# A two-half vision-transformer tower on Trainium2: half 1's projection, normalising and routing queued ahead of the first expert slots

## The chip, the cores and the metric

One core of a Trainium2 chip runs the whole program. Its engines work side by side, each through a queue of its own in program order: TensorE (PE in the profile, with PEld for its weight loads), VectorE (DVE), ScalarE (ACT), GpSimd (POOL) and SyncE (SP, which issues most DMAs). They are ordered against one another by semaphores alone. The metric is the device time of one execution in microseconds, the median of several.

## The reference

64 images of 64x64 with 3 channels become 16 patches each, so 1024 tokens of width 128. Then one transformer layer, all in fp32:

```python
h = tok(x)                                   # patch embedding, 768 -> 128
h = h + attention(layernorm(h))              # 8 heads of 16, 16 tokens per image, projections Wq Wk Wv Wo
x2 = layernorm(h)
y  = layernorm(x2) * ln_g + ln_b             # the tower normalises twice
logits = y @ w_r.T + b_r                     # 8 experts
two best experts per token, softmax of their two logits as gates
mixed = sum over the two of gate * (gelu(y @ W1[e] + b1[e]) @ W2[e] + b2[e])     # 128 -> 512 -> 128
out = h + (x2 + mixed)
```

## The kernel before, in words

The tokens are split in two halves of 512 (32 images each, HG = 4 groups of 128 rows). Every stage takes `half` as its argument, and one function per engine lists the calls in the order in which that engine runs them. That list, written out by hand, is what sets the order of the work.

Before the experts, each half goes through patch embedding, normalising, Q, K and V, scores, softmax and the weighted sum. From there its path to the experts is: `attended(half)` on ScalarE copies the attention result out of PSUM (L603); `project(half)` on TensorE multiplies it by Wo (L409); `residual(half)` and `twice_normalised(half)` on VectorE add it to the residual stream, take the moments, and write the rows `n_sb` (L766 to L703); `router_rows(half)` on TensorE transposes those rows (L354, a helper that other transposes share); `to_router(half)` on ScalarE copies them out with ln_g and ln_b (L608); `router(half)` on TensorE makes the logits (L421); `choose(half)` on VectorE finds the two best experts and the counts (L788 to L803); `rank(half)` on TensorE ranks the tokens of each expert (L430, L432); `place(half)` on VectorE turns that into a destination row for each token and an expert for each tile (L810 to L826).

The experts then work on sorted tokens. `scatter(half)` on GpSimd issues 8 indirect DMAs (L311) that write each token's row twice into `sorted_x` in HBM, one place per chosen expert. SyncE's `load_slots(half)` waits for these and reads the sorted rows back in two DMAs: the first round of three tiles (L242), then the other twelve (L243). Each half is 15 tiles of 128 rows, each tile for one expert, in rounds of three; the 30 tiles run as one stream. For each round TensorE's `slots(r)` transposes three tiles (L458) and VectorE's `transposed(r)` copies them out with ln_g and ln_b (L858). For each tile VectorE's `fetch(n)` copies the tile's expert weights into a ring of six (L853), TensorE's `up(n)` does the first layer (L472), ScalarE applies gelu (four instructions at L629), TensorE's `down(n)` does the second layer (L482), and ScalarE copies the result out (L619). GpSimd writes each finished tile's rows to `pair_y` in HBM with one indirect DMA (L330). Its queue is in this order: scatter of half 0, `base(0)` (L319, an add), scatter of half 1, `base(1)`, then the 15 tile writes of half 0, then the 15 of half 1. After a half's 15 writes have landed, SyncE reads the pairs back, VectorE's `combine` (L886) adds them with their gates, and SyncE stores the output.

`pair_ids(half)` on VectorE (L834 to L837) reads the sorted rows once loaded and makes the row numbers for the tile writes; `once_normalised(half)` makes the rows that `base(half)` adds; `gates` and `bias2` handle the gate values and the second bias. Half 1's steps stand in the lists between the tile rounds of half 0.

Of the kernel before, what the change touches and what calls it, by code (L numbers as in the profile page):

```python
# [34 lines left out]
ROUND = 3  # L35
# [6 lines left out]
RING = 2 * ROUND  # L42
# [9 lines left out]
def vit_tower(nc, x_t, w_tok, w_attn, rows, cols, w_router, b_router, w1, b1, w2, b2, sorted_x, pair_y, out):  # L52
# [5 lines left out]
    with ExitStack() as ctx:  # L58
# [277 lines left out]
        def _(pe):  # L336
# [54 lines left out]
            def weighted(half):  # L391

                pe.wait_ge(s_pbd, sum(P_SHARE[:half + 1]))
                pe.wait_ge(s_pbda, IPG * (half + 1) - sum(P_SHARE[:half + 1]))
                pe.wait_ge(s_vp, half + 1)
                for j in range(HG):
                    for w in range(2):
                        for c in range(HEADS // 2):
                            strip = slice(2 * DH * c, 2 * DH * (c + 1))
                            last = nc.tensor.matmul(bank[5 + half][strip, j * P:(j + 1) * P], v_two[:, half, j, w, strip],  # L400
                                                    p_bd[:, half, j, 2 * c + w].rearrange("p i s -> p (i s)"),
                                                    start=(w == 0), stop=(w == 1))
                last.then_inc(s_pv, 1)

            def project(half):

                pe.wait_ge(s_at, half + 1)
                for j in range(HG):
                    last = nc.tensor.matmul(bank[(7, 0)[half]][:, j * D:(j + 1) * D], att_t[:, half, j * P:(j + 1) * P],  # L409
                                            wqkvo[:, 3], start=True, stop=True)  # L410
                last.then_inc(s_o, 1)

            def router_rows(half):

                pe.wait_ge(s_norm, HALVES + half + 1)
                transposes(bank[1 + half], rows_of(half), s_tr)

            def router(half):
                pe.wait_ge(s_hht, half + 1)
                for j in range(HG):  # L420
                    last = nc.tensor.matmul(bank[ROUTE_BANKS[half]][:, j * EXPERTS:(j + 1) * EXPERTS],  # L421
                                            hh_t[:, half, j * P:(j + 1) * P], wr_sb[:], start=True, stop=True)
                last.then_inc(s_lg, 1)

            def rank(half):


                pe.wait_ge(s_counts, half + 1)
                to = bank[ROUTE_BANKS[half]][:, 0:(HG + 1) * EXPERTS].rearrange("p (g e) -> p g e", e=EXPERTS)
                nc.tensor.matmul(to, below[:], both[:, half], start=True, stop=False)  # L430
                for j in range(1, HG + 1):
                    last = nc.tensor.matmul(to[:, j:HG + 1], ones[:], both[:, half, 0:HG + 1 - j], start=False, stop=(j == HG))  # L432
                last.then_inc(s_rank, 1)
# [17 lines left out]
            def slots(r):  # L451
                half, q = divmod(r, ROUNDS)
                pe.wait_ge(s_slots[half][min(q, 1)], 16)
                if r >= 2:

                    pe.wait_ge(s_slt, r - 1)
                for j in range(ROUND):
                    last = nc.tensor.transpose(bank[SLOT_BANKS[r % 2]][:, j * P:(j + 1) * P],  # L458
                                               slots_sb[:, half, q * ROUND + j, 0:D], ident[:])
                last.then_inc(s_st, 1)  # L460

            def up(n):

                r, b = divmod(n, ROUND)
                if b == 0:
                    pe.wait_ge(s_slt, r + 1)
                pe.wait_ge(s_wcopy, n + 1)
                if n >= 2:

                    pe.wait_ge(s_gelu, FC * (n - 1))  # L470
                for c in range(FC):
                    last = nc.tensor.matmul(bank[HID_BANKS[n % 2]][:, c * P:(c + 1) * P], wbuf[:, n % RING, c * P:(c + 1) * P],  # L472
                                            slots_t[:, r % 2, b * P:(b + 1) * P], start=True, stop=True)
                last.then_inc(s_hid, 1)

            def down(n):
                pe.wait_ge(s_gelu, FC * (n + 1))
                if n >= 2:

                    pe.wait_ge(s_yo, n - 1)  # L480
                for c in range(FC):
                    last = nc.tensor.matmul(bank[OUT_BANKS[n % 2]][:, 0:D], hid[:, n % 2, c],  # L482
                                            wbuf[:, n % RING, W2_AT + c * D:W2_AT + (c + 1) * D],
                                            start=(c == 0), stop=(c == FC - 1))
                last.then_inc(s_y, 1)

            def rows_of(half):
                return lambda j: n_sb[:, half * HG + j, 0:D]
# [35 lines left out]
            transposes(bank[4], weights_of(1), s_pT)  # L524
            rank(0)
            weighted(1)
            slots(0)
            project(1)
            up(0)
            for n in range(1, HALVES * TILES):  # L530
                if n % ROUND == ROUND - 1 and n + 1 < HALVES * TILES:
                    slots(n // ROUND + 1)
                up(n)
                down(n - 1)

                if n == ROUND - 1:
                    router_rows(1)
                if n == ROUND:
                    router(1)
                if n == 2 * ROUND - 1:  # L540
                    rank(1)
                if n == 4 * ROUND - 1:
                    transpose_gates()
                if n == 5 * ROUND - 1:
                    bias2()
# [3 lines left out]
        def _(act):  # L549
# [51 lines left out]
            def attended(half):  # L601
                act.wait_ge(s_pv, half + 1)
                nc.scalar.activation(att_t[:, half], bank[5 + half][:], ACT.Identity).then_inc(s_at, 1)  # L603

            def to_router(half):

                act.wait_ge(s_tr, HALVES + half + 1)
                nc.scalar.activation(hh_t[:, half], bank[1 + half][:], ACT.Identity, scale=cols_sb[:, 2:3],  # L608
                                     bias=cols_sb[:, 3:4]).then_inc(s_hht, 1)
# [12 lines left out]
            def expert_round(r, buf, first=False):  # L622

                for b in range(ROUND):
                    n = r * ROUND + b
                    par = (buf * ROUND + b) % 2
                    act.wait_ge(s_hid, n + 1)
                    for c in range(FC):
                        nc.scalar.activation(hid[:, par, c], bank[HID_BANKS[par]][:, c * P:(c + 1) * P],  # L629
                                             ACT.Gelu, bias=wbuf[:, buf * ROUND + b, B1_AT + c:B1_AT + c + 1]).then_inc(s_gelu, 1)  # L630
                    if not (first and b == 0):
                        copy_output(n - 1, 1 - par)
# [16 lines left out]
            exponentials(1)  # L649
            spread_weights(1)  # L650
            attended(1)
            expert_round(0, 0, first=True)
            to_router(1)
            expert_round(1, 1)
            expert_round(2, 0)
            gate_tanh(0)
# [12 lines left out]
        def _(dve):  # L669
# [91 lines left out]
            def residual(half):  # L761

                hs = slice(half * HG, (half + 1) * HG)
                dve.wait_ge(s_hbo, half + 1)
                dve.wait_ge(s_o, half + 1)
                link(nc.vector.tensor_tensor(h_sb[:, hs], bank[(7, 0)[half]][:].rearrange("p (g d) -> p g d", d=D),  # L766
                                             hbo_sb[:, hs], ALU.add))
                moments(h_sb, half)
# [79 lines left out]
            def fetch(n, b, first=False):  # L848

                if not first:  # L850
                    dve.wait_ge(s_y, n - RING + 1)
                e = dve.value_load(tile_row[:, bass.ds(n, 1)], min_val=0, max_val=EXPERTS - 1)
                nc.vector.tensor_copy(wbuf[:, b], experts[:, bass.ds(e * BUNDLE, BUNDLE)]).then_inc(s_wcopy, 1)  # L853
# [57 lines left out]
            dve.wait_ge(s_texp, 1)  # L911
            for n in range(RING):
                fetch(n, n, first=True)
            dve.wait_ge(s_cols, 16)
            transposed(0, 0)
            residual(1)
            twice_normalised(1)
            transposed(1, 1)
            pair_ids(0)
            once_normalised(1)  # L920
            for b in range(ROUND):
                fetch(RING + b, b)
            choose(1)
            transposed(2, 0)
            place(1)
            dve.wait_ge(s_texp, 2)
            fetch(RING + ROUND, ROUND)
            transposed(3, 1)
            for b in range(1, ROUND):
                fetch(RING + ROUND + b, ROUND + b)  # L930
            for b in range(ROUND):
                fetch(2 * RING + b, b)
            gates(0)
# [51 lines left out]
```

## Time and profile before

| | us |
|---|---|
| median of 3 runs (lowest, highest) | 150.78 (150.55, 152.15) |
| the profiled execution | 152.07 |
| its span, first to last instruction | 150.0 |
| TensorE busy (share of the span) | 102.8 (69%) |
| VectorE | 79.3 (53%) |
| ScalarE | 62.6 (42%) |
| GpSimd | 60.2 (40%) |
| chain that ended last, share of GpSimd | 33% |
| mean granted TensorE clock | 0.884 of full |

The busy share is an average over stages with different limits: the kernel starts with loads and patch embedding, goes through attention of both halves until about 62 us, waits for the sorted rows of half 0 until about 70 us, and runs the expert tiles from there to 138 us. The share of an engine in the chain that ended last tells more: it is the share of the span in which that engine's own work is what the end waited for. The profiled execution took 152.07 us, of which 2.07 lie outside its span, and it is 1.29 above the median of the runs.

### The profile page before, as it was taken

The page shows a single profiled execution, that of the slowest core. Times are in us where ns is not written, and L with a number is a line of the kernel's source. Part 1 is how long each engine was busy: PE and PEld are TensorE (multiplying, and loading weights), DVE is VectorE, ACT ScalarE, POOL GpSimd, SP SyncE. Part 2 cuts the span into 40 slices and gives each one's busy share as a digit, 9 for nine tenths or more (in the row PEclk, how much of TensorE's full clock was granted, in tenths as well). Part 3 has the DMA queues.
Part 4 walks back from the last instruction along what each step waited for, and adds up shares of the span by engine and source line. Part 5 has one row for each costly group of instructions (what it writes and reads, how often), then busy time and mean ns, then how long its engine had stood idle before and what let it go on. Part 6 is the DMA issues. An engine that isn't in the chain of part 4 may idle for free.

```text
span 150.0 us, 2825 instructions
## 1 busy us (share of the span) xinstructions
PE 102.8 (69%) x966; PEld 94.1 (63%) x966; DVE 79.3 (53%) x269; ACT 62.6 (42%) x189; POOL 60.2 (40%) x72
## 2 busy tenths in 40 slices
PE   0699975934763604402999999995899999998000
PEld 0589953714642505302989999994499999997000
DVE  0000889578689776400689679760345545560032
ACT  2100018346512194500167667662366676675000
POOL 8800330000000017880000038787787877877500
PEclk9999999999997555555699999999999999999955
DMA  4999999995000001116300001118411125111153
GB/s 126 337 367 355 243 152 210 382 369 196 4 0 4 0 0 36 53 53 167 101 7 0 0 0 53 60 36 221 135 57 52 35 64 175 45 52 52 52 166 114
DMA packets 18412, 17.00 MB, mean 113 GB/s; under 512 B 3168, under 2 KB 14592, under 8 KB 18400
## 3 DMA queue, kind: packets, MB, share of 16 engines
q1 hardware_dynamic: 16352, 13.60, 32.7%
q0 software_dynamic: 1472, 3.03, 6.0%
q10 hardware_dynamic: 576, 0.21, 0.5%
q8 instruction: 7, 0.11, 0.4%
q14 instruction: 5, 0.04, 0.1%
HBM read 11.28 MB, written 5.55 MB: 112 GB/s over the span
## 4 chain that ended last, share of the span: by engine, by line
issue 34%; POOL 33%; PE 15%; DMA 10%; DVE 2%; ACT 2%; SPq 1%; POOLq 1%; DVEq 0%
POOL pair_y L330 20%; POOL sorted_x L311 11%; PE bank L347 4%; PE bank L472 4%; DMA x_sb<-in_x_t 4%; PE bank L482 3%; DMA x_sb<-sorted_x 2%; POOL hbo_sb L302 2%; ACT hid L629 2%; DMA sorted_x<-n_sb,dest 2%; DMA pair_y<-v_sb,ids 1%; DMA v_sb<-pair_y 1%; DVE hbo_sb L886 1%; PE bank L409 1%; PE bank L458 1%
## 5 line engine op out<-in xcount | busy, mean ns | idle before, releaser
L629 ACT ACTIVATE hid<-bank,wbuf 128x128 f32<-128x128 f32 x120 | 34.1, 369 | 33.1 <-PE bank L472 33.0
L311 POOL DMA_INDIRECT sorted_x<-n_sb,dest x16 | 17.3, 1082 | 58.6 <-DVE dest L821 33.5
L330 POOL DMA_INDIRECT pair_y<-v_sb,ids x30 | 31.7, 1056 | 9.0 <-issue 7.5
L472 PE MATMUL bank<-slots_t,wbuf 128*128 128x128 f32 x240 | 32.5, 280 | 0.7 <-DVE slots_t L858 0.7
L482 PE MATMUL bank<-wbuf,hid 128*128 128x128 f32 x240 | 31.9, 276 | 0.7 <-ACT hid L629 0.7
L472 PEld LDWEIGHTS bank<-slots_t,wbuf 128*128 128x128 f32 x240 | 29.8, 196 | 1.8 <-DVE slots_t L858 1.8
L482 PEld LDWEIGHTS bank<-wbuf,hid 128*128 128x128 f32 x240 | 29.2, 192 | 1.1 <-ACT hid L629 1.1
L853 DVE COPY wbuf<-experts 128x1028 f32 x30 | 21.2, 709 | 12.6 <-PE bank L482 9.0
L347 PE MATMUL bank<-wtok_sb,x_sb 128*128 128x128 f32 x96 | 14.9, 326 | 5.2 <-DMA x_sb<-in_x_t 5.2
L347 PEld LDWEIGHTS bank<-wtok_sb,x_sb 128*128 128x128 f32 x96 | 14.1, 237 | 5.8 <-DMA x_sb<-in_x_t 5.3
L858 DVE TENSOR_SCALAR slots_t<-bank,cols_sb 128x384 f32<-128x384 f32 x10 | 6.7, 674 | 12.4 <-PE bank L458 12.4
L458 PE MATMUL bank<-ident,x_sb 128*128 128x128 f32 x30 | 5.4, 291 | 10.5 <-DMA x_sb<-sorted_x 10.5
L458 PEld LDWEIGHTS bank<-ident,x_sb 128*128 128x128 f32 x30 | 3.7, 149 | 11.2 <-DMA x_sb<-sorted_x 11.2
L886 DVE SCALAR_TENSOR_TENSOR hbo_sb<-v_sb,gate,hbo_sb 128x128 f32<-128x128 f32 x16 | 4.6, 346 | 11.2 <-DMA v_sb<-pair_y 11.1
L400 PE MATMUL bank<-spread,v_two 128*32 128x128 f32 x128 | 5.6, 347 | 6.8 <-issue 4.8
L619 ACT ACTIVATE v_sb<-bank 128x128 f32 (+1 forms) x30 | 8.8, 292 | 1.3 <-PE bank L482 1.3
L400 PEld LDWEIGHTS bank<-spread,v_two 128*32 128x32 f32 x128 | 4.9, 141 | 7.0 <-issue 4.8
L729 DVE TENSOR_TENSOR h_sb<-bank,rows_sb 128x512 f32<-128x512 f32 x2 | 1.4, 692 | 14.2 <-PE bank L347 14.2
L562 ACT ACTIVATE y_t<-bank 128x512 f32<-128x512 f32 x2 | 1.2, 597 | 16.6 <-PE bank L354 16.6
L598 ACT ACTIVATE spread<-pt_sb,mask 128x512 f32<-128x512 f32 x11 | 7.0, 710 | 2.8 <-DVE pt_sb L755 2.7
L302 POOL TENSOR_TENSOR hbo_sb<-h_sb,rows_sb 128x512 f32<-128x512 f32 x2 | 2.5, 1270 | 12.8 <-DVE h_sb L729 12.8
L380 PE MATMUL bank<-spread,k_two 128*32 128x128 f32 x128 | 3.9, 274 | 1.9 <-DVE spread L710 1.9
(112 smaller groups left out, 112.2 us busy)
## 6 DMA issues: line engine op xcount, KB each, us to landing
experts<-in_w SPq DMA_DIRECT2D x16, 256.0 KB, 5.5
x_sb<-in_x_t SPq DMA_DIRECT2D x7, 384.0 KB, 7.5
sorted_x<-zeros SPq DMA_DIRECT2D x2, 975.0 KB, 15.5
x_sb<-sorted_x SPq DMA_DIRECT2D x2, 780.0 KB, 5.3
v_sb<-pair_y SPq DMA_DIRECT2D x8, 128.0 KB, 2.5
out_tokens<-hbo_sb SPq DMA_DIRECT2D x8, 64.0 KB, 1.7
pair_y<-v_sb,ids POOLq DMA_INDIRECT x30
x_sb<-sorted_x SPq DMA_DIRECT2D x2, 195.0 KB, 2.7
```

The costliest lines, as they stand in the source:

```text
L311: pool.indirect_dma_start(out=sorted_x[half], out_offset=bass.IndirectOffsetOnAxis(ap=dest[:, half, k, j:j + 1], axis=0), in_=n_sb[:, half ...
L330: pool.indirect_dma_start(out=pair_y[half], out_offset=bass.IndirectOffsetOnAxis(ap=ids[:, half, t:t + 1], axis=0), in_=y_sb[:, half, t], ...
L347: last = nc.tensor.matmul(bank[half][:, j * D:(j + 1) * D], patches_sb[:, g, c], wtok_sb[:, c], start=(c == 0), stop=(c == KC - 1))
L400: last = nc.tensor.matmul(bank[5 + half][strip, j * P:(j + 1) * P], v_two[:, half, j, w, strip], p_bd[:, half, j, 2 * c + w].rearrange("p ...
L458: last = nc.tensor.transpose(bank[SLOT_BANKS[r % 2]][:, j * P:(j + 1) * P], slots_sb[:, half, q * ROUND + j, 0:D], ident[:])
L472: last = nc.tensor.matmul(bank[HID_BANKS[n % 2]][:, c * P:(c + 1) * P], wbuf[:, n % RING, c * P:(c + 1) * P], slots_t[:, r % 2, b * P:(b + ...
L482: last = nc.tensor.matmul(bank[OUT_BANKS[n % 2]][:, 0:D], hid[:, n % 2, c], wbuf[:, n % RING, W2_AT + c * D:W2_AT + (c + 1) * D], start=(c ...
L598: nc.scalar.activation(spread_out(half, i), pt_sb[:, half], ACT.Copy, scale=mask16[:, i:i + 1]).then_inc(s_pbda, 1)
L619: nc.scalar.activation(y_rows[:, bass.ds(n * D, D)], bank[OUT_BANKS[par]][:, 0:D], ACT.Copy).then_inc(s_yo, 1)
L629: nc.scalar.activation(hid[:, par, c], bank[HID_BANKS[par]][:, c * P:(c + 1) * P], ACT.Gelu, bias=wbuf[:, buf * ROUND + b, B1_AT + c:B1_AT ...
L853: nc.vector.tensor_copy(wbuf[:, b], experts[:, bass.ds(e * BUNDLE, BUNDLE)]).then_inc(s_wcopy, 1)
L858: nc.vector.tensor_scalar(slots_t[:, buf], bank[SLOT_BANKS[buf]][:, 0:ROUND * P], cols_sb[:, 2:3], cols_sb[:, 3:4], ALU.mult, ALU.add).the ...
```

## The change

No instruction is added or removed on any engine. Half 1's steps move in three queues:

- TensorE: `project(1)` and `router_rows(1)` now stand before `slots(0)`, and `router(1)` right after it. Before, `project(1)` stood after `slots(0)`, `router_rows(1)` after tile n = 2 of the loop and `router(1)` after n = 3. `rank(1)` moves from n = 5 to n = 1, between `up(1)` and `down(0)`.
- ScalarE: `to_router(1)` moves from behind the first expert round to before it.
- VectorE: `residual(1)` and `twice_normalised(1)` now stand before `transposed(0, 0)`, and `choose(1)` and `place(1)` right behind it, ahead of `transposed(1, 1)`. Before, `choose(1)` stood behind three fetches and `place(1)` behind `transposed(2, 0)`. The fetches of tiles 9 to 11 are now together ahead of `transposed(3, 1)`.

GpSimd's and SyncE's lists are unchanged.

```diff
@@ TensorE
             weighted(1)
+            project(1)
+            router_rows(1)
             slots(0)
-            project(1)
+            router(1)
             up(0)
             for n in range(1, HALVES * TILES):
                 if n % ROUND == ROUND - 1 and n + 1 < HALVES * TILES:
                     slots(n // ROUND + 1)
                 up(n)
+                if n == 1:
+                    rank(1)
                 down(n - 1)
-                if n == ROUND - 1:
-                    router_rows(1)
-                if n == ROUND:
-                    router(1)
-                if n == 2 * ROUND - 1:
-                    rank(1)
@@ ScalarE
             attended(1)
+            to_router(1)
             expert_round(0, 0, first=True)
-            to_router(1)
@@ VectorE
                 fetch(n, n, first=True)
+            residual(1)
+            twice_normalised(1)
             dve.wait_ge(s_cols, 16)
             transposed(0, 0)
-            residual(1)
-            twice_normalised(1)
+            choose(1)
+            place(1)
             transposed(1, 1)
             pair_ids(0)
             once_normalised(1)
             for b in range(ROUND):
                 fetch(RING + b, b)
-            choose(1)
             transposed(2, 0)
-            place(1)
             dve.wait_ge(s_texp, 2)
-            fetch(RING + ROUND, ROUND)
+            for b in range(ROUND):
+                fetch(RING + ROUND + b, ROUND + b)
             transposed(3, 1)
-            for b in range(1, ROUND):
-                fetch(RING + ROUND + b, ROUND + b)
```

## Rows read from the trace of the kernel before

**Rows 1.** The page: granted TensorE clock in tenths, 40 slices of 3.75 us.

```profile
PEclk9999999999997555555699999999999999999955
```

**Rows 2.** The chain that ended last: start us, us, what.

```profile
88.50 0.97 POOL sorted_x L311
...
100.84 1.39 POOL pair_y L330
...
140.39 2.23 DMA pair_y<-v_sb,ids
```

**Rows 3.** Timeline, 57 to 78 us: start us, us, engine, line, operation [idle before].

```profile
57.38 4.42 DVE L853 COPY wbuf<-experts 128x1028 f32 x6 [1.26 <-issue]
...
61.83 0.60 ACT L603 ACTIVATE q_t<-bank 128x512 f32<-128x512 f32 x1 [3.80 <-PE bank L400]
62.44 1.28 ACT L629 ACT_TABLE_LOAD   x1
...
70.44 0.90 PE L458 MATMUL bank<-ident,x_sb 128*128 128x128 f32 x3 [8.66 <-DMA x_sb<-sorted_x]
...
71.13 1.91 PE L409 MATMUL bank<-wqkvo,q_t 128*128 128x128 f32 x8
...
72.84 2.58 PE L472 MATMUL bank<-slots_t,wbuf 128*128 128x128 f32 x16
73.15 0.69 DVE L766 TENSOR_TENSOR h_sb<-bank,hbo_sb 128x512 f32<-128x512 f32 x1 [1.03 <-PE bank L409]
...
74.56 2.17 ACT L629 ACTIVATE hid<-bank,wbuf 128x128 f32<-128x128 f32 x8 [10.83 <-PE bank L472]
...
75.75 1.16 PE L482 MATMUL bank<-wbuf,hid 128*128 128x128 f32 x8 [0.34 <-ACT hid L629]
...
77.21 1.11 DVE L703 TENSOR_SCALAR n_sb<-h_sb,mv,rstd 128x128 f32<-128x128 f32 x4
```

**Rows 4.** TensorE's timeline at the low clock: transposes and a router.

```profile
48.14 1.87 PE L421 MATMUL bank<-wr_sb,y_t 128*128 128x8 f32 x8 [0.87 <-ACT y_t L608]
...
51.24 1.12 PE L354 MATMUL bank<-ident,e_sb 128*128 128x128 f32 x4 [1.23 <-DVE e_sb L749]
```

**Rows 5.** Timeline, half 1's routing before, 79 to 89 us.

```profile
79.50 0.78 ACT L608 ACTIVATE y_t<-bank,cols_sb 128x512 f32<-128x512 f32 x1
...
82.62 0.18 DVE L788 TENSOR_TENSOR lg<-bank,br_sb 128x32 f32<-128x32 f32 x1
...
84.33 0.19 DVE L803 TENSOR_TENSOR both<-oh 128x32 bf16<-128x32 f32 x1
...
86.18 0.19 DVE L810 TENSOR_TENSOR more<-bank,full 128x32 f32<-128x32 f32 x1 [1.07 <-PE bank L432]
...
88.04 0.17 DVE L821 CAST dest<-dest_f 128x8 int32<-128x8 f32 x1
...
88.74 0.17 DVE L826 TENSOR_SCALAR tile_expert<-tile_f 128x15 int32<-128x15 f32 x1
```

**Rows 6.** TensorE's weight loads in the timeline: tile 3, and tile 4's first pass.

```profile
79.19 0.97 PEld L472 LDWEIGHTS bank<-slots_t,wbuf 128*128 128x128 f32 x8
...
80.08 0.97 PEld L482 LDWEIGHTS bank<-wbuf,hid 128*128 128x128 f32 x8
...
81.87 0.97 PEld L472 LDWEIGHTS bank<-slots_t,wbuf 128*128 128x128 f32 x8
```

**Rows 7.** TensorE's timeline where half 1's tiles begin.

```profile
103.55 0.55 PE L458 MATMUL bank<-ident,x_sb 128*128 128x128 f32 x3 [1.86 <-DMA x_sb<-sorted_x]
...
105.82 1.98 PE L447 MATMUL bank<-b_blk,g_t 32*128 32x512 f32 x4
108.48 1.16 PE L472 MATMUL bank<-slots_t,wbuf 128*128 128x128 f32 x8 [0.69 <-DVE slots_t L858]
```

**Rows 8.** Timeline: ScalarE's copy of the last tile.

```profile
138.39 0.28 ACT L619 ACTIVATE v_sb<-bank 128x128 f32<-128x128 f32 x1 [1.08 <-PE bank L482]
```

**Rows 9.** One stretch: PE, PEld, DVE, ACT, POOL busy; granted clock, DMA share, GB/s.

```profile
74.00:75.00 1.00, 1.00 (x10) 1.00 (x10) 0.96 (x7) 0.44 (x2) 0.00 (x0) 0.93 0.03 8
```

## The prediction, made before the changed kernel was run

> **What bounds the kernel now.** First the page's row of the granted clock: half clock from slice 13 to slice 18 (48.75 to 71.25 us), full clock from slice 20 on until the tail, so the tile stream runs at full clock [rows 1]. Then the chain of waits that ended last. From 88.50 us to the end of the tile stream it is GpSimd and nothing else: eight scatters of half 1, an add, then thirty tile writes, the last issued at 140.39 [rows 2]. From the first write at 100.84 to the last there are 29 steps, so one every (140.39 - 100.84) / 29 = 1.364 us. The tile stream itself is just faster: ScalarE's copy of the last tile is done at 138.39 + 0.28 = 138.67 [rows 8], 1.72 us before GpSimd gets to write it. So two chains end close together, and whatever frees GpSimd alone is worth at most 1.7 us; the rest must come out of the tile stream on TensorE.
>
> Next I looked at what the tile stream waits for. TensorE stops once in it for long: at the beginning of half 1's tiles. The transposes at 103.55 come after 1.86 us idle, in wait for the sorted rows of half 1. After the second bias, 105.82 + 1.98 = 107.80, it waits again until 108.48, 0.7 us, because VectorE's copy of the slots stood behind a step that waits for the later load [rows 7]. Together 2.6 us, and both go back to the time at which half 1's scatter began.
>
> Last, what TensorE, VectorE and ScalarE do before the stream: from 62.4 (the attention result copied out, then a table load) to 70.44 all three have nothing to do; they wait for the scatter and the loads of half 0 [rows 3]. `project(1)` could have run from 62.5, but stood behind `slots(0)`.
>
> **The change, on the path to the first tile.** No work is added, so this is times and orders. Half 1's path, worked out with the rows' durations:
> - `project(1)` starts at 61.83 + 0.60 = 62.43, takes 1.91 at the low clock (it ran there in the row as well): 64.4. VectorE is free since 57.38 + 4.42 = 61.80.
> - `residual(1)` to the rows of `twice_normalised(1)`: from 73.15 to 77.21 + 1.11 = 78.32 in the row, 5.17 us. So 64.4 + 0.1 + 5.17 = 69.7. All of this lies under the wait for half 0's rows and costs nothing [rows 3]. GpSimd's scatter descriptors until 66.4 are beside it; the small operations of this step I cost at nothing there.
> - `router_rows(1)` on TensorE: four transposes, 1.12 at the low clock [rows 4]: 69.8 to 70.9. The sorted rows come at 70.44, so `slots(0)` is now 0.5 late: 70.9 to 71.8 [rows 3].
> - `to_router(1)` on ScalarE takes 0.78 [rows 5], from 70.95 to 71.75, beside `slots(0)`. The table load of 1.28, which stood behind `attended(1)`, now comes behind this copy, to 73.0; the first gelu needs it at about 74.6, so that covers it. Without the cover it would cost its 1.28.
> - `router(1)` at 71.85: eight passes at the low clock took 1.87 [rows 4]: 73.7. It takes the place of `project(1)` (71.34 to 72.84 before [rows 3]). `up(0)` starts at 73.7 in place of 72.84, 0.9 late.
>
> **The clock.** Before, TensorE was at half clock, 1.2 GHz, until 74 us and at full clock, 2.4 GHz, from then on (0.93 is the mean of the microsecond from 74 [rows 9]; the slices before are at half [rows 1]), after working without a gap since 70.44 [rows 3]. `up(0)` and `up(1)` ran mostly at the low clock: 16 passes in 2.58, and the first gelu began at 74.56. Two bounds for the changed kernel: `up(0)` all at full clock takes 0.89 (gelu from 74.65), or all at half clock 1.7 (gelu from 75.5). I take the first, since TensorE now works without a gap from 69.8 on, earlier than before. Then the first gelu starts as before (74.6) and `down(0)` is ready for it at 75.8, as in the row at 75.75.
>
> Here a page speaks against me. The Trainium skill, page "TensorE: Matmul & The Clock Gate", section "Part 4: PE-mode transpose", says that transposes do not count as work towards the full clock in the way that matmuls do. Seven transposes now stand at the head of this stretch and a router of 8 columns behind them; by that rule the clock comes later than I take it, which is rival B. The trace before cannot tell, because the projection stood right behind three transposes.
>
> **The change, in the first rounds.** `choose(1)` starts at 73.8 and takes 84.33 + 0.19 - 82.62 = 1.90 [rows 5]: 75.7. `rank(1)` on TensorE waits for it behind `up(1)` (ends 75.5): 75.75 to 76.05. `down(0)`, queued behind, starts 0.3 late. `place(1)` takes 88.04 + 0.17 - 86.18 = 2.03 to the destinations and 88.74 + 0.17 - 86.18 = 2.73 in all [rows 5]: destinations at 78.1, done at 78.8. `transposed(1, 1)` is queued behind: 0.7 more, 79.5. TensorE comes to `up(3)` after `down(0)`, `slots(1)`, `up(2)`, `down(1)`: 76.05 + 3 x 0.89 + 0.33 = 79.1, and so waits 0.4 for VectorE. Its weight loads for `up(3)` start at about 79.45, in place of 79.19 [rows 6].
>
> From there the stream only gains. Between tile 3 and tile 4 lay 81.87 - 79.19 = 2.68, three passes at 0.89 (80.08 - 79.19 for one) [rows 6]; the third was `router(1)`, now gone: -0.9, and the stream is 0.65 early. `rank(1)` at tile 5 is gone: -0.2. VectorE is not behind with its fetches any more when it comes to the gates (-0.1 to -0.2 on TensorE). So 1.0 early at tile 12.
>
> **Half 1's scatter.** GpSimd started it 88.50 - 88.21 = 0.29 behind the destinations [rows 2, 5]. Now: 78.1 + 0.3 = 78.4, which is 10.1 earlier. Its whole queue moves with it: first tile write at 100.84 - 10.1 = 90.7, and if nothing else held it, the last at 140.39 - 10.1 = 130.3 [rows 2]. The sorted rows of half 1 came 103.55 - 88.50 = 15.05 behind the first scatter [rows 2, 7]: now at 93.5, and the rest of them some 4 later, while TensorE wants them at 103.55 - 1.9 - 1.0 = 100.6. Both waits, 2.6 us together, disappear. What is late next is the stream itself, TensorE pass behind pass.
>
> VectorE's copies of weights now fall beside these scatters; they did so before too, and a descriptor step then took up to 1.4 in place of 0.96. GpSimd has 4.8 us in hand (130.3 against the 135.1 below), so a few such steps cost nothing. SyncE's order is unchanged: it only issues half 1's two loads 10 us earlier, into a time when the queues carry nothing large.
>
> **The end.** Stream: 1.0 + 2.6 = 3.6 early: last copy done at 138.67 - 3.6 = 135.1. Does GpSimd catch up by then? Tile t is copied at about 77.3 + 1.99 t (first at 77.3, last at 135.1), GpSimd could write it at 90.7 + 1.364 t; the lines cross at t = 21. From there it waits for each tile, and its last write starts 0.2 behind the copy, 135.3, in place of 140.39 [rows 2]. The tail behind it (landing, reading back, combining, storing) is unchanged, 150.0 - 140.39 = 9.6. So the gain is 5.1 us: span 144.9, this execution 152.07 - 5.1 = 147.0, and against the median of the runs 150.78 - 5.1 = **145.7**.
>
> **The rivals.**
> - B, the clock comes late. `router(1)`, `up(0)` and `up(1)` run at the low clock: the first gelu at 75.5, `up(1)` ends 77.1, `rank(1)` 77.4, `place(1)` done at 80.2, `up(3)` at 80.9, 1.4 later than I have it. The scatter still starts 8.7 early and hides. Gain 3.7, median 147.1. For it: short work and transposes in this stretch, and the page's rule. Against: the unbroken work.
> - C, GpSimd stays the bound. Then the gain is that of its start, limited by the stream: it would need each of 38 steps 0.13 longer (4.8 us in hand / 38) through VectorE's copies falling beside them, 1.5 in place of 1.364. Time: one or two us above the forecast, 147. For it: steps of 1.39 and 1.42 beside VectorE's large copies. Against: the same copies stood beside the same steps before, and the mean was 1.364.
> - D, slower: the low clock holds into the tile stream. A tile costs two passes of 0.89 at full clock and twice that at half, so each tile at the low clock adds 1.8 us, and from the third on the gain of 5.1 is gone; with six tiles the median is 150.8 - 5.1 + 10.7 = 156.4. For it: at 48 us a router and transposes with idle stretches between them ran at half clock. Against: before, the clock was up 3.6 us after TensorE began and never fell in the 64 us of the stream [rows 1].
> - E, the change does nothing that shows: only if the two long chains end where they did. That needs the scatter of half 1 not to start earlier, which would take `choose(1)` waiting for something not moved; I find none.
>
> **How the numbers follow.** Forecast 0.63, B 0.19, C 0.09, D 0.04, E 0.05. The forecast's own range is 144.7 to 146.7: the runs before differ by 1.6 among themselves, and the steps have some 0.5 either way. Below it, 143.9 allows some 1 us more if the clock is up before `router(1)` (its passes then take 0.9 in place of 1.87), with part of that scatter. B and C reach up to 148.0 with the same scatter. So 143.9 to 148.0. A difference of 1% is what a measurement of this kernel can tell from no change: faster than 149.3 holds the forecast, B, C: 0.92; within 1% E and the near part of D: 0.05; slower the rest of D: 0.03.
>
> **What the profile after would show.** Right: the chain that ended last goes through TensorE's passes and ScalarE, not through 38 GpSimd steps; GpSimd's first scatter of half 1 near 78.4 and a gap in its row between writes after 120; no wait on TensorE for sorted rows of half 1; `up(0)` near 73.7; `up(3)` with a wait for VectorE; last tile copy near 135.1; full clock from about 74. Wrong: a clock of 0.50 beyond 75, GpSimd without gaps to the end, `router_rows(1)` starting after 70.5 with `slots(0)` behind it, or a table load behind the first `up`.

## The result, and the profile after

The changed kernel took 148.67 us (median; 148.21 to 148.97) against 151.47 us for the kernel before, run beside it; the ratio is 0.9855, 95% interval 0.982 to 0.9891. Ratios leave out slow executions (here the 154.86 us of the kernel before); the profiled executions of e4 and e12 below were slow ones, 1.7% and 3.0% above the fastest of theirs. So the change is worth 1.1 to 1.8%, where 5.1 us (3.4%) had been forecast: the direction was right and the size was not, and 148.67 lies above the range, which ended at 148.0. The profiled execution has a span of 147.2 us, 2.8 less than before.

The page of the kernel after: busy tenths and the granted clock in 40 slices of 3.68 us, then the chain that ended last, by engine.

```profile
POOL 8800330000000007873001888878778778755500
PEclk9999999999997555555556999999999999999965
...
PE 61%; DVE 19%; DMA 7%; issue 5%; ACT 4%; SPq 1%; POOL 1%; DVEq 0%; POOLq 0%; ACTq 0%
```

GpSimd has gone from 33% of the chain to 1%, and TensorE from 15% to 61%: the bound moved as forecast. But the row of the clock has two slices more at half than before [rows 1], and they lie where the tile stream begins.

Timeline of the kernel after around that point, the rows that answer to [rows 3 to 6]; lines of the program are two less than before.

```profile
62.32 2.07 PE L409 MATMUL bank<-wqkvo,q_t 128*128 128x128 f32 x8 [0.71 <-ACT q_t L601]
...
64.50 0.69 DVE L764 TENSOR_TENSOR h_sb<-bank,hbo_sb 128x512 f32<-128x512 f32 x1 [2.86 <-PE bank L409]
...
66.29 1.27 POOL L319 TENSOR_TENSOR hbo_sb<-h_sb,z_sb 128x512 f32<-128x512 f32 x1
66.55 1.05 DVE L771 TENSOR_SCALAR var<-mv 128x4 f32<-128x4 f32 x1
...
70.61 1.11 PE L354 MATMUL bank<-ident,n_sb 128*128 128x128 f32 x4 [6.21 <-DVE n_sb L701]
...
71.51 0.85 PE L458 MATMUL bank<-ident,x_sb 128*128 128x128 f32 x3
...
72.59 1.88 PE L421 MATMUL bank<-wr_sb,y_t 128*128 128x8 f32 x8 [0.23 <-ACT y_t L606]
...
74.32 3.76 PE L472 MATMUL bank<-slots_t,wbuf 128*128 128x128 f32 x16
...
76.41 1.14 ACT L627 ACTIVATE hid<-bank,wbuf 128x128 f32<-128x128 f32 x4 [2.57 <-PE bank L472]
...
78.06 1.99 PE L482 MATMUL bank<-wbuf,hid 128*128 128x128 f32 x8
...
80.55 0.98 POOL L311 DMA_INDIRECT sorted_x<-n_sb,dest  x1 [12.99 <-DVE dest L819]
```

The reader is to see three things. The projection runs at 62.3, under the wait, as meant. VectorE's L771, four elements long, takes 1.05 us in place of 0.17 and ends with GpSimd's add: 66.55 + 1.05 = 67.60, 66.29 + 1.27 = 67.56. And the sixteen up passes take 3.76 us in place of 2.58, the eight down passes 1.99 in place of 1.16: half clock. In stretches of 1 us (the columns of [rows 9]):

```profile
78.00:79.00 1.00, 1.00 (x10) 1.00 (x9) 0.66 (x4) 0.88 (x4) 0.00 (x0) 0.50 0.00 0
79.00:80.00 1.00, 1.00 (x7) 1.00 (x6) 0.86 (x5) 0.26 (x2) 0.00 (x0) 0.57 0.00 0
80.00:81.00 1.00, 1.00 (x11) 1.00 (x10) 0.91 (x6) 0.28 (x1) 0.45 (x1) 1.00 0.00 0
```

The full clock came at 79.9 us, after TensorE had worked since 70.61 with one gap of 0.23 us; before, at 74.1. The end of the stream in the kernel after, ScalarE's last copy and GpSimd's last writes, which answer to [rows 2, 8]:

```profile
134.46 0.96 POOL L330 DMA_INDIRECT pair_y<-v_sb,ids  x1 [0.83 <-ACT v_sb L617]
136.25 0.96 POOL L330 DMA_INDIRECT pair_y<-v_sb,ids  x1 [0.83 <-ACT v_sb L617]
137.05 0.28 ACT L617 ACTIVATE v_sb<-bank 128x128 f32<-128x128 f32 x1 [1.08 <-PE bank L482]
137.60 0.96 POOL L330 DMA_INDIRECT pair_y<-v_sb,ids  x1 [0.40 <-ACT v_sb L617]
```

GpSimd now waits for ScalarE, some 0.8 us before each of the late writes but the last, and the last one starts 0.27 behind the copy. The two waits of [rows 7] are gone. The stream itself is only 1.34 us earlier than before (137.33 against 138.67), not 3.6.

### The profile page after: what moved, and what is told of

It reads as the page before. It is cut to its first block, busy times and chain, and to the rows that moved or that the text cites. A ratio compares the mean times of both kernels' runs of the same rounds, so it can differ in the third digit from the quotient of the medians.

```text
span 147.2 us, 2825 instructions
## 1 busy us (share of the span) xinstructions
PE 105.5 (72%) x966; PEld 96.6 (66%) x966; DVE 82.0 (56%) x269; ACT 62.8 (43%) x189; POOL 63.0 (43%) x72
## 4 chain that ended last, share of the span: by engine, by line
PE 61%; DVE 19%; DMA 7%; issue 5%; ACT 4%; SPq 1%; POOL 1%; DVEq 0%; POOLq 0%; ACTq 0%
PE bank L472 20%; PE bank L482 18%; PE bank L347 8%; PE bank L400 4%; DMA x_sb<-in_x_t 4%; PE bank L409 2%; PE bank L458 2%; DVE st L679 2%; PE bank L354 2%; DVE n_sb L701 2%; DMA pair_y<-v_sb,ids 2%; DMA v_sb<-pair_y 1%; DVE spread L756 1%; DVE spread L708 1%; PE bank L380 1%
## 5 line engine op out<-in xcount | busy, mean ns | idle before, releaser
L311 POOL DMA_INDIRECT sorted_x<-n_sb,dest x16 | 19.1, 1192 | 50.8 <-DVE dest L819 46.5
L330 POOL DMA_INDIRECT pair_y<-v_sb,ids x30 | 32.7, 1089 | 11.4 <-issue 6.0
L472 PE MATMUL bank<-slots_t,wbuf 128*128 128x128 f32 x240 | 33.6, 286 | 0.0
L482 PE MATMUL bank<-wbuf,hid 128*128 128x128 f32 x240 | 32.7, 281 | 0.3 <-ACT hid L627 0.3
L851 DVE COPY wbuf<-experts 128x1028 f32 x30 | 22.8, 767 | 16.8 <-PE bank L482 13.9
L472 PEld LDWEIGHTS bank<-slots_t,wbuf 128*128 128x128 f32 x240 | 30.8, 201 | 0.9 <-issue 0.8
L347 PE MATMUL bank<-wtok_sb,x_sb 128*128 128x128 f32 x96 | 14.0, 314 | 6.0 <-DMA x_sb<-in_x_t 5.9
L354 PE MATMUL bank<-ident,n_sb 128*128 128x128 f32 x16 | 3.5, 357 | 8.4 <-DVE n_sb L701 8.4
L354 PEld LDWEIGHTS bank<-ident,n_sb 128*128 128x128 f32 x16 | 2.3, 179 | 9.1 <-DVE n_sb L701 6.5
L606 ACT ACTIVATE y_t<-bank,cols_sb 128x512 f32<-128x512 f32 x2 | 1.6, 778 | 13.5 <-PE bank L354 13.5
```

The source lines that it names most:

```text
L311: pool.indirect_dma_start(out=sorted_x[half], out_offset=bass.IndirectOffsetOnAxis(ap=dest[:, half, k, j:j + 1], axis=0), in_=n_sb[:, half ...
L330: pool.indirect_dma_start(out=pair_y[half], out_offset=bass.IndirectOffsetOnAxis(ap=ids[:, half, t:t + 1], axis=0), in_=y_sb[:, half, t], ...
L347: last = nc.tensor.matmul(bank[half][:, j * D:(j + 1) * D], patches_sb[:, g, c], wtok_sb[:, c], start=(c == 0), stop=(c == KC - 1))
L354: last = nc.tensor.transpose(to[:, j * P:(j + 1) * P], src(j), ident[:])
```

## The experiments

The loads at the start vary from execution to execution, and move everything behind them: half 0's first scatter began at 53.98 to 56.91 us. So the traces are compared by distances in us from that scatter. The clock's moments ("up": from half to full, "down": back to half) are read from stretches of 0.5 us. Each row is one execution.

| trace | clock up | first gelu | half 1's scatter | last copy | end of span |
|---|---|---|---|---|---|
| before | 18.4 | 18.84 | 32.77 | 82.95 | 94.28 |
| forecast | before 18.9 | 18.9 | 22.7 | 79.4 | 89.2 |
| after | 24.3 | 20.84 | 24.98 | 81.76 | 91.63 |
| after again (e5) | 21.8 | 20.85 | 24.68 | 81.28 | 91.18 |
| four fillers (e1) | 11.0, down 17.8, up 21.2 | 19.28 | 23.40 | 80.01 | 89.93 |
| before with fillers (e2) | 8.0, down 14.8, up 18.2 | 18.44 | 32.37 | 83.85 | 93.86 |
| router late (e3) | 24.5 | 19.76 | 25.87 | 82.47 | 92.35 |
| add late (e4) | 21.6 | 19.96 | 24.09 | 81.43 | 91.29 |
| six fillers (e6) | 11.5, stays | 18.77 | 22.37 | 78.86 | 88.71 |
| five fillers, add late (e7) | 11.3, stays | 17.79 | 21.37 | 78.18 | 88.06 |
| normalising alone (e8) | 21.6 | 18.45 | 33.37 | 83.32 | 94.60 |
| transposes as fillers (e9) | 10.9, down 14.4, up 24.6 | 20.86 | 25.00 | 82.37 | 92.20 |
| short fillers (e10) | 24.1 | 20.86 | 24.99 | 81.67 | 91.52 |
| dummy projection (e11) | 18.1 | 18.82 | 32.75 | 82.73 | 94.07 |
| e7, slots' copy first (e12) | 11.4, down 42.2, up 45.6 | 17.87 | 23.48 | 81.50 | 91.38 |

**First question: is it the clock, or the chain of waits?** Theory: the late clock ate the gain. Rival: the loss lies in the chain and in GpSimd's steps. Experiment e1 gives TensorE work for nothing in its idle time (the edit is written out here; in the runs it is a small helper):

```diff
             project(1)
+            for _ in range(4):
+                nc.tensor.matmul(bank[3][:], wqkvo[:, 0], y_t[:, 0], start=True, stop=True)
             router_rows(1)
```

> The changed kernel with four matmuls of 512 columns, whose result is overwritten, put on TensorE between half 1's projection and the transposes of its rows, where TensorE was idle from 64.4 to 70.6 us. Theory (the late clock ate the gain: half clock until 79.9 us): the clock is up before the transposes at 70.6, router, two up passes and one down run at full clock and are done 3 to 4 us earlier, the stream starts that much earlier, the scatter of half 1 starts near 77.3 in place of 80.55; last tile copy near 134, about 145.3 us in all. Rival (the loss lies in the wait chain and in GpSimd's steps, not in the clock): no change, 148 to 149. If the clock does not rise the fillers end near 72.5 and it is 2 us slower.

Measured: 146.04 us against 152.49 of before beside it, ratio 0.957 (0.9499 to 0.9642). The clock came up at 66.6, but did not hold, as stretches of e1 show:

```profile
72.00:73.00 1.00, 0.77 (x7) 0.77 (x7) 0.48 (x1) 0.98 (x2) 0.00 (x0) 1.00 0.44 104
73.00:74.00 1.00, 1.00 (x8) 1.00 (x8) 0.60 (x6) 0.48 (x1) 0.00 (x0) 0.73 0.07 16
76.00:77.00 1.00, 1.00 (x10) 0.94 (x10) 0.19 (x1) 0.44 (x3) 0.00 (x0) 0.56 0.02 8
```

It fell at 73.5, after the fillers had ended at 69.07 and TensorE had idled for 1.6 us, transposed, idled 0.5 and run the router. The router ran at full clock (1.06 us) and the first up pass in part; about half of what the theory asked for. The last copy came 1.75 us earlier than in the kernel after, and the time was 146.04 where the theory said 145.3 and the rival 148 to 149. The rival falls.

The same in the kernel before, six matmuls ahead of `slots(0)` (e2):

> The kernel before with six such matmuls between the weighted sum of half 1 and the first slots, where TensorE was idle from 61.8 to 70.4 us. Theory: slots, projection and first up pass run at full clock, half 1's chain and scatter start 1.5 to 2 us earlier (88.5 to about 86.7), and since GpSimd is the bound from there on, the end comes 1.5 to 2 us earlier: ratio to before 0.987 to 0.990. Rival (clock not the matter): ratio 1.00.

Measured: ratio 0.9878 (0.9785 to 0.9972), in the range, but the trace does not bear the reason out. The clock fell again at 70.7, as the first slots came, half 1's scatter was 0.4 us earlier, not 1.5 to 2, and the end 0.4. The clock also fell in mid-stream, to half from 108.2 to 111.6 us, and the last copy came 0.9 us later than in the kernel before (83.85 against 82.95); that cost nothing, since GpSimd's last write, at 140.13, was still behind it (139.69). Whether more than that 0.4 is real stays open.

**Second question: what held the clock down?** Experiment e3 moves the router one place:

```diff
             slots(0)
-            router(1)
             up(0)
+            router(1)
```

> The changed kernel with half 1's router behind the first tile's up pass in place of before it. If the router's eight short passes hold the clock down: it rises 3 to 4 us after the up pass begins (near 77 us in place of 79.9), the first gelu comes near 75 in place of 76.4, and the time is about 1.5 us shorter, 147. Rival (the transposes at the head, or the phase of the clock, hold it down, not the router): the clock rises no earlier than 79, the router's result is 2 us later for the choice of experts, scatter of half 1 at 82, time 148.5 to 149.5.

Measured: 150.07 us, ratio 0.9859 (0.9783 to 0.9935), as with the change itself, and the clock 24.5 us behind the first scatter. That is on the rival's side: the clock rose at 78.8 and not near 77, and the time did not fall to 147. (Not all of the rival's numbers came: half 1's scatter was 0.9 us later, not 2, and the median 0.6 above its range.) But the router now stood between `up(0)` and `up(1)`, so it was out of the head and still in the stretch; the experiment could not acquit it.

Experiment e8 makes only one part of the change, on the kernel before: `project(1)` ahead of `slots(0)`, `residual(1)` and `twice_normalised(1)` ahead of `transposed(0, 0)`; all else keeps its place.

> One part of the change alone, on the kernel before: projection, residual and the second normalising of half 1 ahead of the first slots; the transposes, router, ranking, choice and placing of half 1 stay between the tile rounds. The first up pass starts near 72.1 in place of 72.84, half 1's scatter still starts near 88 since its ranking keeps its place behind tile 5, and GpSimd bounds the end: ratio to before 0.993 to 1.00. If it were the early projection that brings the gain and not the early scatter, the ratio would be 0.985 as with the whole change.

Measured: 152.47 against 151.68, ratio 1.0069 (1.0019 to 1.0119), outside the expected 0.993 to 1.00. Half 1's ranking kept its place, its scatter started 0.6 us later by the traces (33.37 against 32.77), and nothing was gained; so the gain of the whole change needs the early scatter and does not come from the early projection. Alone, the early projection costs 0.7%, which I had not expected to show. Its trace, in which nothing else differs at the head of the stream, has the clock up 3.2 us later than before, with no router ahead of the first tiles. The head does differ in two things at once: the projection's passes are gone from it, and TensorE waits there for VectorE's copy of the slots.

Experiment e11 adds to e8 a copy of the projection's eight passes, for nothing, where they had stood:

```diff
             project(1)
             slots(0)
+            for j in range(HG):
+                nc.tensor.matmul(bank[3][:, j * D:(j + 1) * D], y_t[:, 0, j * P:(j + 1) * P], wqkvo[:, 3], start=True, stop=True)
             up(0)
```

> The kernel with the early projection and normalising alone, and the projection's eight passes of 128 columns repeated for nothing behind the first slots, where they stood before the change. If it was the loss of these passes at the head of the stream that made the clock late, it rises near 74 again as in the kernel before (77.1 without them), and the first gelu comes at about the same distance from the first scatter as in the kernel before, 18.8 us. If not, it rises near 77 and the first gelu is 0.9 us later than that, 19.8.

Measured: the clock up 18.1 us behind the first scatter (18.4 before, 21.6 in e8), the first gelu at 18.82 (18.84 before). TensorE in e11 and, in the second fence, in e8:

```profile
69.45 0.90 PE L458 MATMUL bank<-ident,x_sb 128*128 128x128 f32 x3 [6.19 <-DMA x_sb<-sorted_x]
70.14 1.92 PE L497 MATMUL bank<-wqkvo,y_t 128*128 128x128 f32 x8
71.85 2.26 PE L472 MATMUL bank<-slots_t,wbuf 128*128 128x128 f32 x16
```

```profile
70.09 0.90 PE L458 MATMUL bank<-ident,x_sb 128*128 128x128 f32 x3 [5.77 <-DMA x_sb<-sorted_x]
...
71.83 3.79 PE L472 MATMUL bank<-slots_t,wbuf 128*128 128x128 f32 x16 [0.84 <-DVE slots_t L858]
```

So the projection behind the first slots was no dead weight there: it filled the 0.84 us in which TensorE waits for VectorE's copy of the slots, and with its passes the clock was up for most of the up passes. Its time (ratio 0.9956, 0.9835 to 1.0076) is too loose to say more.

This is strong, not final. Each moment of the clock is from one execution, and e5 below shows it 2.5 us apart in two executions of one kernel. The mean granted clocks of whole executions point the same way but weakly: 0.860 over the ten of e8 against 0.871 over the thirteen of the kernel before beside them. And the profiled execution of the kernel before, with 0.884, is as high as any of the 27 of that kernel run beside the experiments (0.846 to 0.884), so the clock that the prediction started from may have been an early one. Nor do e8 and e11 part the missing passes from the wait of 0.84 us; in the kernel after, the wait is 0.23 us and the clock is late all the same.

Two experiments fill the idle time of the changed kernel with the suspects themselves. First 20 transposes (e9):

> The changed kernel with 20 extra transposes (0.28 us each at the low clock, result overwritten) in TensorE's idle time ahead of half 1's own, in place of the four wide matmuls. If transposes do not count as work for the clock, it stays at half through them and rises no earlier than in the changed kernel (77.7 to 79.9 us). If they count as matmuls do, it rises before 70 as with the wide fillers (66.5 to 68.4).

Then twelve matmuls of 8 columns, the router's form (e10):

> The same place filled with twelve extra matmuls of 8 columns, like the router's (24 passes, 0.23 us each at the low clock). If short passes do not count as work for the clock, it stays at half beyond 77; if they do, it rises before 70.

Stretches of e9, then of e10:

```profile
66.00:67.00 1.00, 1.00 (x7) 1.00 (x6) 0.93 (x8) 0.00 (x0) 0.97 (x2) 0.53 0.23 75
67.00:68.00 1.00, 1.00 (x10) 0.87 (x8) 1.00 (x1) 0.00 (x0) 1.00 (x1) 1.00 0.20 67
...
70.00:71.00 1.00, 0.00 (x0) 0.00 (x0) 1.00 (x4) 0.00 (x0) 0.00 (x0) 0.68 0.98 278
...
80.00:81.00 1.00, 1.00 (x8) 1.00 (x8) 0.90 (x6) 0.28 (x1) 0.00 (x1) 0.70 0.00 0
```

```profile
62.00:68.00 6.00, 5.74 (x28) 5.64 (x27) 4.63 (x20) 0.00 (x0) 3.36 (x4) 0.50 0.24 61
77.00:78.00 1.00, 1.00 (x7) 1.00 (x6) 0.83 (x6) 0.69 (x3) 0.00 (x0) 0.50 0.00 0
78.00:79.00 1.00, 1.00 (x11) 1.00 (x11) 0.90 (x6) 0.28 (x1) 0.03 (x1) 0.96 0.00 0
```

Behind the same projection, transposes brought the clock up at 66.9 (the sequel: TensorE idle from 68.1, the clock down at 70.4, up again only at 80.6). Short passes kept TensorE busy for 5.7 of 6 us, and it stayed at half clock all through. Times: ratios 0.9851 (0.9763 to 0.9939) and 0.9737 (0.9641 to 0.9833), both from few executions; neither differs clearly from the change itself.

**Third question: does the clock hold if TensorE never idles, and what is it worth?** Experiment e5 is the changed kernel again as an anchor; e6 has six fillers in place of e1's four.

> The changed kernel as it is, as the anchor for the three beside it. If the late clock belongs to its order of work, the clock rises again 8 to 10 us after the transposes of half 1's rows begin (79.85 against 70.61 in the first trace); if it is a matter of chance, it rises somewhere else, and the first gelu comes at a different distance. Time 148 to 149, ratio 0.98.

> The changed kernel with six fillers in place of four, so that TensorE has no idle time left before half 1's transposes (four ended at 69.07 and left 1.6 us; the clock fell again at 73.4 and was back at 76.6). Theory (idle time ahead of the transposes and the router is what lets the clock fall): it stays up through the first tiles, both up passes take 0.9 each in place of 3.47 together, and the time is 1.2 to 1.6 us below that with four fillers, about 144.6. Rival (transposes and short passes let it fall whatever stands before): it falls again near 73 to 75 and the time is as with four, 145.5 to 146.5.

Measured: e5 149.22 us, ratio 0.9888 (0.9784 to 0.9991); e6 146.4 us, ratio 0.9641 (0.956 to 0.9722). The two intervals do not overlap, so the fillers' gain on the change is clear of the noise. TensorE's timeline of e6:

```profile
65.51 6.75 PE L496 MATMUL bank<-y_t,wqkvo 128*128 128x512 f32 x12
...
72.10 0.60 PE L354 MATMUL bank<-ident,n_sb 128*128 128x128 f32 x4
72.53 0.49 PE L458 MATMUL bank<-ident,x_sb 128*128 128x128 f32 x3
...
73.56 1.06 PE L421 MATMUL bank<-wr_sb,y_t 128*128 128x8 f32 x8 [0.54 <-ACT y_t L612]
74.48 2.03 PE L472 MATMUL bank<-slots_t,wbuf 128*128 128x128 f32 x16
```

The clock came up at 68.4 and stayed. Router 1.06 in place of 1.87, up passes 2.03 in place of 3.48 in e5, and the last copy 2.4 us earlier than in e5. Against e1 the end comes 1.2 us earlier by the traces, as the theory had it, but the medians do not show it (146.4 and 146.04, beside different runs of the kernel before): the clock held, which the rival denied, while the time is the rival's 145.5 to 146.5 and not 144.6. In e5 the clock came up 21.8 behind the first scatter and not 24.3: its moment varies by 2.5 us for one and the same kernel. In neither trace was it up before the first gelu.

**The shared port.** Experiment e4 moves GpSimd's add:

```diff
             scatter(0)
-            base(0)
             scatter(1)
+            base(0)
             base(1)
```

> The changed kernel with GpSimd's add for half 0 moved behind the scatter of half 1. In the changed kernel VectorE's first small tensor-scalar of half 1's second normalising took 1.05 us in place of 0.17, ending with GpSimd's add (66.29 to 67.56). Theory of the shared port: it takes 0.17 again and half 1's rows are done near 69.7 in place of 70.56, slots start with the rows at about 70.9 and the time is up to 0.9 us shorter, about 148. Rival (the duration has another cause, or the clock rises at the same moment and takes the gain back): no difference over 0.3 us.

Measured: 148.23 us, ratio 0.9697 (0.9605 to 0.9788), the theory's "about 148". From its trace (150.2 us) only distances are read. L771 took 0.17 us, the first gelu came 0.89 us earlier than in e5, at 19.96. But in this trace the last copy came no earlier (81.43 and 81.28): the two adds, now together, stood beside VectorE's fetches. VectorE, GpSimd and TensorE in e4:

```profile
92.70 5.09 DVE L851 COPY wbuf<-experts 128x1028 f32 x3
...
93.38 2.50 POOL L319 TENSOR_TENSOR hbo_sb<-h_sb,z_sb 128x512 f32<-128x512 f32 x2
...
99.77 0.28 PE L439 MATMUL bank<-ident,G 128*32 128x128 f32 x1 [0.27 <-DVE G L844]
100.36 1.16 PE L472 MATMUL bank<-slots_t,wbuf 128*128 128x128 f32 x8 [0.31 <-DVE slots_t L856]
```

Three fetches of 0.70 took 5.09, the gates came late and TensorE waited twice. These two waits took back 0.58 of the 0.89 us won at the head. Whether the version as a whole gains is not settled: the trace says no, the ratio says yes (its interval lies below that of the change itself, 0.982 to 0.9891, though it overlaps that of e5).

**Together.** Experiments e7 (five fillers, add late) and e12 (e7 with `transposed(1, 1)` ahead of `place(1)`):

> Five fillers and GpSimd's add for half 0 behind half 1's scatter, to see whether the two fit together. Half 1's rows are ready 0.9 us earlier (near 69.7), the transposes end near 70.5 as half 0's sorted rows land, the first up pass starts near 71.9 in place of 73.1 with four fillers. Time 0.8 to 1.2 us below the six fillers alone if the clock holds in both; no more than 0.3 below it if the landing of half 0's rows is the next bound.

> The five fillers and the late add, and VectorE's copy of the second round's slots ahead of the placing of half 1. TensorE's wait for that copy at tile 3 (0.38 us) goes; half 1's scatter starts about 1.5 us later (22.9 us behind the first scatter in place of 21.4), which GpSimd can bear if it still waits for ScalarE's copies in the last writes. Time 0.3 to 0.4 us below the version without it, ratio to before 0.957 to 0.961; if GpSimd becomes the bound again, the same or slower.

Measured: e7 146.19 us, ratio 0.9613 (0.9513 to 0.9714), a first gelu at 17.79 and an end 0.65 us ahead of e6, where 0.8 to 1.2 had been expected; the medians of the two are 0.2 apart and not to be told from one another. e12 146.74, ratio 0.9622 (0.9537 to 0.9708): TensorE's wait for VectorE's copy at tile 3 is gone, but no gain is shown. In its profiled execution (149.73 us, 3 above the median of the version) TensorE waited in mid-stream:

```profile
96.86 0.28 PE L439 MATMUL bank<-ident,G 128*32 128x128 f32 x1 [0.71 <-DVE G L850]
97.82 0.28 PE L439 MATMUL bank<-ident,G 128*32 128x128 f32 x1 [0.68 <-DVE G L850]
98.41 1.86 PE L472 MATMUL bank<-slots_t,wbuf 128*128 128x128 f32 x8 [0.30 <-DVE slots_t L862]
100.06 1.91 PE L482 MATMUL bank<-wbuf,hid 128*128 128x128 f32 x8
101.77 1.21 PE L472 MATMUL bank<-slots_t,wbuf 128*128 128x128 f32 x8
```

After three waits of 0.71, 0.68 and 0.30 us the clock was at half from 98.7 to 102.1, in the middle of the stream, and a tile's two layers took 1.9 us each. That the waits brought it down is not shown: it is one trace. The versions with wide fillers on the change (e1, e6, e7, e12) beat both kernels; e6 is the simplest in which the clock held.

## Why the prediction was wrong, point by point

- **What bounds the kernel.** Right. GpSimd from 88.5 on, the stream 1.7 us behind it, two waits of 2.6 us on TensorE. e8 shows it from the other side: with the scatter left in its place, nothing is gained. One slip of reading: "`up(0)` and `up(1)` ran mostly at the low clock" is not so; the full clock came 1.3 us into their 2.58 us, and most of the sixteen passes ran at full.
- **Half 1's path under the wait.** Right in its order, mis-sized in one term: "the small operations of this step I cost at nothing there", beside GpSimd. One of them cost 0.88 us; half 1's rows were ready at 70.56 in place of 69.7, and the router began 0.9 us late (its own sign of being wrong, `router_rows(1)` after 70.5, came: 70.61). e4 takes the add away and the 0.88 goes. The table load, as forecast, was covered (72.56 to 73.84, the first gelu at 76.41). The prediction looked only at what GpSimd's scatters meet, and `base(0)`, which follows them in the same queue, now met VectorE; before, VectorE had idled through it. The Trainium skill, page "SBUF — State Buffer", section "SBUF: two separate sides", says that VectorE in a two-port mode and GpSimd lock one another out of a shared pair of ports for whole instructions; the trace agrees, 1.05 us against 0.17, ending with the add. That L771 runs in such a mode is not shown by any trace.
- **The clock.** This is the step that failed: "I take the first, since TensorE now works without a gap from 69.8 on". It came at 79.9 (77.8 in e5), not before 74.6. Even its other bound, `up(0)` at half clock, was short: 1.8 us from `up(0)` to the first gelu, where 2.09 were measured. Both ups and the first down ran at half clock: 1.1 us more to the first gelu, 2.2 to the end of `down(0)`. With the 0.9 of the port, `slots(1)` was 3.1 us later than forecast (24.3 against 21.2 behind the first scatter); some 0.5 came back because `up(3)` no longer waited for VectorE, and the last copy was 2.4 late, 1.9 in e5. In e6, where the clock is held up, the stream is 0.5 ahead of the forecast. So the clock is shown as the cause: holding it up is worth 2.4 us at the last copy and 2.8 us of the median (e5 to e6). Some 0.8 of that is the router at full clock (1.06 in place of 1.87), which the forecast had not counted on.
- **Why it came late.** This is argued, from single traces. The trace before had the likely answer in a place that I read as cost alone: `project(1)` between `slots(0)` and `up(0)`. In e8 its passes are taken from there and the clock is late; in e11 like ones are put there and it comes 3.5 us earlier, at the place it had before. In the changed kernel the short passes of the router stand there instead, and in e10 24 passes like these left the clock at half. The rule that I weighed, that transposes do not count as matmuls do (the Trainium skill, page "TensorE: Matmul & The Clock Gate", section "Part 4: PE-mode transpose"), is not borne out by these traces: in e9 the clock came up during transposes behind the projection, and in e5, idle behind the same projection, it did not (the traces list these transposes as matmuls with `ident`; whether they are of the kind that the page means, no trace shows). Rival B had the right event, a late clock, and named the short work too, but transposes as well; its 147.1 was too low since it let the clock up before `down(0)` and had nothing of the port.
- **The first rounds.** `choose(1)` 1.9, `rank(1)` behind `up(1)`, `place(1)` 2.7: all as forecast, from a later start. Half 1's scatter began at 80.55, 2.1 late, still 7.9 earlier than before, and both waits vanished.
- **GpSimd in hand.** Right that it was no longer the bound, by less than reckoned: "a few such steps cost nothing" held only just. From its first scatter to its first tile write lay 14.1 us (94.66 - 80.55) in place of 12.3, one scatter alone taking 2.44 us while VectorE copied weights beside it, and GpSimd caught up at tile 25, not 21. Rival C fell.
- **The end.** Right: the last write 0.27 behind the copy and a tail of 9.6 us (147.2 - 137.60).
- **The chances.** A sum was off by 0.01: 0.63, 0.19 and 0.09 make 0.91, not 0.92. The late clock had 0.19, and its 147.1 was nearer to the measured 148.67 than the forecast's 145.7; neither reached it, since the late clock and GpSimd's add came together.

What stays open: why the clock's moment varies by 2.5 us in the same kernel; whether the order of the work alone made it late, since e8 and e11 are one trace each; whether e4's gain lasts to the end; and how much of e2's gain is real.

## What to carry to other kernels

When work is moved out of a stretch in which TensorE wakes from idle, ask what those passes did for its clock, not only what they cost: here, in one trace each, the clock was up 3.5 us earlier with them than without. Price the head of a stream at the low clock as well as at the full one, and let the range hold both. Filling idle TensorE time with throwaway wide matmuls was worth about as much as the reordering itself (149.2 to 146.4 us, where the reordering gave 151.7 to 149.2). And when an engine's work slides to another time, look at everything that is then queued on its neighbour, the small add as well as the long scatters.

## What the runs showed of the hardware

- Matmuls of 8 columns, back to back for 5.1 us, left the granted clock at 0.50; with matmuls of 512 columns in the same place it rose to full (they began at 64.3, it rose at 66.6 in e1), and with 20 transposes too (64.6 and 66.9 in e9); in all three the projection's eight passes stood in front.
- The clock was seen to fall in mid-stream twice: behind three waits of 0.71, 0.68 and 0.30 us (e12), and in e2 at 108.2, behind a wait of 1.76 us, the second bias, whose matmuls use 32 rows, and a wait of 0.45. In the kernel before, the same sequence with waits of 1.86 and 0.69 us [rows 7] did not bring it down, so the cause is open.
- VectorE and GpSimd held one another up far beyond the length of the shorter: a 4-element operation 0.88 us, two fetches of 0.70 took 3.12 in the kernel after, three took 5.09 in e4, and a scatter step 2.44 in place of 0.96, with three weight copies beside it (83.10 to 85.42).
